# Issuing the store of the combine weights three weight pieces earlier

### What is the reference?

```python
logits = x @ router_w.T + expert_bias[None, :]
probs = sigmoid(logits)
top_w, top_idx = top_k(probs, 8)
top_w = top_w / (sum(top_w) + 1e-9) * 2.5
combine = zeros((T, 160)).at[arange(T)[:, None], top_idx].set(top_w)
h1 = silu(einsum('th,eih->eti', x, w_gate))        # x: 256 tokens x 128 on a core
h1w = h1 * combine.T[:, :, None]
routed = einsum('eti,ehi->th', h1w, w_down)
shared = silu(x @ w_gate_shared.T) @ w_down_shared.T
```

### What does the change do?

Of the 17 weight pieces (numbers 0 to 16 of the load order) that SyncE issued ahead of the store of the combine weights, 14 stay ahead of it and three stand behind it, between the store and the wait for its landing. The number of pieces and bytes, and all that the other engines do, are the same.

```diff
-BEFORE_C = 17
-BESIDE_C = 0
+BEFORE_C = 14
+BESIDE_C = 3
```

### What did one profiled run look like?

One profiled execution on the slowest core, in us unless ns is written; L12 is line 12 of the kernel. 1 busy time (PEld: TensorE's weight loads), 2 busy tenths in 40 slices (PEclk: granted clock), 3 DMA queues, 4 the chain that ended last, 5 costly groups with the idle time before them and its releaser, 6 DMA issues.

```text
span 92.5 us, 1857 instructions; the slowest of 8 cores (90.2 to 92.5 us)
## 1 busy us (share of the span) xinstructions
PE 86.7 (94%) x668; PEld 71.0 (77%) x668; DVE 76.0 (82%) x141; ACT 64.9 (70%) x122; POOL 15.6 (17%) x48
## 2 busy tenths in 40 slices
PE   5989999999999999999999799999999999997880
PEld 3657857889869977778898488888889898885670
DVE  4296889998968999999009999999999999999531
ACT  2388579879899899999960497979977884040410
POOL 7099935990300000000000000000000000000000
PEclk9999999999999999999999999999999999999999
DMA  1898999999899999791289998989999886810001
GB/s 21 224 192 227 262 329 309 285 340 358 269 296 298 280 335 340 221 364 46 35 335 280 267 230 273 321 331 321 285 365 337 252 213 200 211 67 0 0 0 57
DMA packets 7817, 21.68 MB, mean 234 GB/s; under 512 B 1089, under 2 KB 2818, under 8 KB 7810
## 3 DMA queue, kind: packets, MB, share of 16 engines
q1 hardware_dynamic: 7664, 21.45, 76.6%
q10 hardware_dynamic: 146, 0.13, 0.4%
HBM read 21.31 MB, written 0.26 MB: 233 GB/s over the span
## 4 chain that ended last, share of the span: by engine, by line
DMA 44%; DVE 29%; issue 10%; SPq 7%; PE 5%; ACT 1%; DVEq 0%
DMA wg<-w_dram 31%; DVE s_all L808 14%; DVE g_l L816 7%; DMA combine<-cT 7%; DMA c_all<-combine 6%; DVE wg L627 4%; DVE wd_l L627 3%; PE bank L1069 2%; ACT g_h L597 1%; PE bank L855 1%; PE bank L856 1%; PE bank L857 1%; SPq L327 1%; SPq L326 1%; SPq L324 1%
## 5 line engine op out<-in xcount | busy, mean ns | idle before, releaser
L808 DVE TENSOR_TENSOR s_all<-s_all,c_all 128x1024 f32<-128x1024 f32 x16 | 19.5, 1225 | 4.8 <-DMA c_all<-combine 4.8
L581 ACT ACTIVATE s_all<-bank 128x512 f32<-128x512 f32 x40 | 21.9, 612 | 1.7 <-PE bank L857 1.3
L855 PE MATMUL bank<-x_h,wg 128*128 128x256 f16 x80 | 21.9, 273 | 0.7 <-DVE wg L627 0.7
L857 PE MATMUL bank<-x_l,wg 128*128 128x256 f16 x80 | 21.8, 273 | 0.0
L856 PE MATMUL bank<-x_h,wg 128*128 128x256 f16 x80 | 21.8, 273 | 0.0
L597 ACT ACTIVATE g_h<-s_all 128x1024 f16<-128x1024 f32 x10 | 10.6, 1063 | 13.2 <-DVE s_all L808 13.1
L1069 PE MATMUL bank<-s_all,wd 128*128 128x256 f32 x80 | 18.9, 379 | 0.0
L1069 PEld LDWEIGHTS bank<-s_all,wd 128*128 128x128 f32 x80 | 14.5, 190 | 1.7
L816 DVE SCALAR_TENSOR_TENSOR g_l<-s_all,g_h 128x1024 f16<-128x1024 f32 x10 | 12.2, 1224 | 1.1 <-ACT g_h L597 1.1
L855 PE MATMUL bank<-g_h,wd_h 128*128 128x256 f16 (+1 forms) x40 | 10.5, 267 | 0.8 <-DVE g_l L816 0.8
L627 DVE SCALAR_TENSOR_TENSOR wg<-wg 128x1024 f16<-128x1024 f32 x9 | 11.0, 1221 | 0.0
(11 more groups left out here) (271 smaller groups left out, 132.1 us busy)
## 6 DMA issues: line engine op xcount, KB each, us to landing
c_all<-combine SPq DMA_DIRECT2D x16, 512.0 KB, 7.0
wg<-w_dram SPq DMA_DIRECT2D x10, 512.0 KB, 7.1
wd<-w_dram SPq DMA_DIRECT2D x10, 512.0 KB, 7.8
s_all<-mats_dram SPq DMA_DIRECT2D x4, 128.0 KB, 4.8
s_all<-mats_dram SPq DMA_DIRECT2D x1, 385.0 KB, 5.9
rsd<-rsgT_dram SPq DMA_DIRECT2D x1, 288.0 KB, 7.5
s_all<-mats_dram SPq DMA_DIRECT2D x1, 256.0 KB, 5.3
res<-x_dram SPq DMA_DIRECT2D x1, 192.0 KB, 3.2
```

Source lines behind the costliest of these rows:

```text
L581: a(s_slot(quad, duo % 2 * 2 * T, 2 * T), U[duo % URING][:], ACT.Silu, scale=1.0 / ES).then_inc(s["s_done"], 1)
L808: e.tensor_tensor(s_slot(quad), s_slot(quad), c_all[:, k % CRING], ALU.mult).then_inc(s["gm"], 1)
L855: mm(dst, lh, rh, start=start, stop=False)
L857: return mm(dst, lh, rl, start=False, stop=stop)
```

### What were the times without the change?

| | before |
|---|---|
| measured time, median of 3 | 94.77 us |
| the profiled execution's own time | 94.56 us |
| span of its slowest core (core 5) | 92.5 us |
| spans of the eight cores | 90.2 to 92.5 us |
| busy PE / DVE / ACT | 94% / 82% / 70% of the span |
| granted TensorE clock, core 5 | 1.000 |
| issue to landing, median: `c_all<-combine` / `wg<-w_dram` / `wd<-w_dram` | 7.0 / 7.1 / 7.8 us |
| DMA moved | 21.68 MB, 234 GB/s in the mean |

### What was expected?

TensorE's own work was taken to bound the expert stage, with VectorE's wait counting only where it makes TensorE wait. Removing TensorE's 1.5 us of waits on the slowest core gave 94.77 - 1.5 = 93.3 us, range 92.3 to 94.7.

### Did it help?

The kernel now needs 1.3% less time.

The changed kernel takes 92.81 us (median of six runs, 92.57 to 93.17), beside 94.23 us for the kernel before in the same six rounds (93.86 to 95.74). The ratio is 0.987, 95% interval [0.983, 0.991]: 1.3% faster, clear of noise, and not by over 2%. The runs also lie closer together, 0.6 us apart; those of the kernel before lie 0.9 us apart, but for one slower execution of 95.74 us.

What follows compares the result with a forecast made beforehand.

Steps and rivals of the forecast that it cites:

- The store goes 3.5 us earlier: Store of the combine weights on core 5: issued behind the fourteenth piece at about 33.5 us instead of 36.98.
- It takes 6.0 us to land, as before: Store's issue to landing on core 5: 6.0 us as before, so the first load back is issued at about 39.5 us.
- The first load back takes the median of 6.9 us: First load of combine weights, core 5: 6.9 us instead of 5.6, landing at 46.4 us, 2.2 us earlier than before.
- VectorE's wait falls to 2.6 us: VectorE's only idle stretch on core 5, up to 48.64 us: falls from 4.78 us to about 2.6 us.
- TensorE can turn at most its 1.5 us of waits into time: Expert stage of core 5: of the 2.2 us earlier landing, TensorE gains at most its waits, 0.8 + 0.7 = 1.5 us.
- The end cannot come down much below 93.3 us: End of the kernel: the fastest cores already lack little work, so 93.3 us is nearly the lowest time.
- The other side: Loads back share the queue with three pieces: first takes 9.7 us, lands at 49.2, 0.6 us later; time 95.4 us.
- The three pieces behind the store only slip: Weight pieces behind the store: slip a microsecond or two at most; needed many quads later, so nothing waits for them.

### Why was the prediction right?

The forecast was 93.3 us, from 94.77, within a range of 92.3 to 94.7, and the change measured 92.81 us. What bounded the kernel, TensorE's own work, was named rightly, and the main steps were right in kind, but most of the sizes were off. The forecast gain of 1.5 us met a measured one of 1.4 us (94.23 to 92.81 us), and that closeness is partly luck: the size of the gain came from one profiled execution, whose slowest core had in truth lost more than 1.5 us but which was itself slower (94.56 us) than the median of six runs. The time itself came out 0.5 us lower than forecast because the three runs it was counted from had a median 0.5 us above that of the six.

The cause, as shown: the loads of the combine weights land earlier, and TensorE no longer runs out of work because of them. Behind the copy of the combine weights into `cT0` TensorE has 57.5 us of work up to the end of the kernel. After the change all eight cores take 57.5 us from that copy, although VectorE still waits 0 to 2.4 us for its loads; before, they took 57.5 to 59.5 us, with waits of 2.2 to 4.8 us. With the round trip of the combine weights taken out altogether the kernel took 92.99 us, no less than with the change, and with 1.3 us of idle matmuls added to the changed kernel it took 94.20 us, 1.4 us more. So the gain is what the late loads had cost TensorE on the slower cores, and it is used up.

*The store goes 3.5 us earlier, because only the weight pieces of 512 KB issued ahead of it held it back.* Right: it was issued at 33.1 to 33.7 us, as soon as its data was there, instead of 35.5 to 37.4 us; on the slowest core of the kernel before it went at 33.22 instead of 36.98 us, 3.8 us earlier.

*It takes 6.0 us to land, as before.* Too long: 3.9 us on that core and 4.3 us in the mean of the cores, where it had taken 5.9. The sixteenth and seventeenth piece no longer stood right ahead of it. What stands behind the store matters little: with both ahead and three pieces behind it took 6.0 us in the mean, with only fourteen pieces ahead 4.3 us with three pieces behind and 3.6 to 3.9 us with none.

*The first load back takes the median of 6.9 us, as the last pieces are in flight; VectorE's wait falls to 2.6 us.* The direction was right, and the load was slower than thought on most cores (7.5 us in the mean from issue to `weigh`, VectorE's multiplication by the combine weights that it is for, and 8.2 us on the now slowest core; 4.6 us before). On the slowest core of the kernel before, for which the figures were made, it was not: the `weigh` started 6.4 us after the issue with no wait at all, where 2.6 us had been expected. In the mean the two misses, of the store and of the load, offset each other: the first `weigh` came 1.6 us earlier in the mean (45.2 instead of 46.8 us), though the load was issued 4.5 us earlier, and VectorE's wait for loads fell from 3.4 to 1.4 us in the mean. The Trainium skill, "DMA: Bandwidth & Descriptors", section "Queues, rings and completion order", says that each DMA engine takes the descriptors of a ring in ring order. The trace agrees as far as it goes: a load issued at 37.89 us behind three pieces of 512 KB was used at 46.07 us, as soon as it was there.

*TensorE can turn at most its 1.5 us of waits into time.* This term was too small. The slowest core of the kernel before (core 5) lost 59.46 - 57.49 = 1.97 us. TensorE's starts on it show the rest (timeline of the kernel before):

```profile
50.91 0.27 PE L857 MATMUL bank<-x_l,wg 128*128 128x256 f16 x1
51.14 0.27 PE L855 MATMUL bank<-g_h,wd_h 128*128 128x256 f16 x1
51.25 0.27 PE L856 MATMUL bank<-g_h,wd_l 128*128 128x256 f16 x1
...
52.34 0.27 PE L857 MATMUL bank<-g_l,wd_h 128*128 128x256 f16 x1
53.33 0.28 PE L855 MATMUL bank<-x_h,wg 128*128 128x256 f16 x1 [0.71 <-DVE wg L627]
...
82.05 1.89 PE L1069 MATMUL bank<-s_all,wd 128*128 128x256 f32 x8
84.42 0.27 PE L855 MATMUL bank<-g_h,wd_h 128*128 128x256 f16 x1 [0.48 <-DVE g_l L816]
...
85.73 1.89 PE L1069 MATMUL bank<-s_all,wd 128*128 128x256 f32 x8
87.91 0.22 PE L855 MATMUL bank<-g_h,wd_h 128*128 128x128 f16 x1 [0.28 <-DVE g_l L816]
```

The 256-column fp16 matmuls start every 0.11 us, but each is shown 0.27 us long. From 52.34 to 53.33 are 0.99 us, so 0.88 us were lost, not 0.71; from 50.91 to 51.14 another 0.12 us were lost that the waits don't list at all. The two stops near the end are 2.37 us from start to start where the same core of the changed kernel has 1.73 (0.64 us), and 2.18 where it has 1.86 (0.32 us). Together that is 0.88 + 0.12 + 0.64 + 0.32 = 1.96 us. The Trainium skill, "Perfetto Trace Analysis", section "Tensor Engine Instruction (MATMUL, LD_WEIGHTS)", says that the end which the profiler reports for a matmul is an estimate, computed from the instruction's size and an SBUF delay. This case fits that, by the overlap of 0.16 us of each such row with the next.

*The end cannot come down much below 93.3 us, as the fastest cores lack little work.* Right in kind, with the floor 0.5 us lower. It could have been worked out from the trace of the kernel before: its core without a loss took 57.49 us from the copy, the latest copy of any core started at 33.20 us, and the execution took 94.56 - 92.5 = 2.1 us more than the longest span, which adds up to 92.8 us. The core that had lost most ended 2.2 us earlier, 0.2 us of which is an earlier copy; but the slowest core is now the one whose copy came last (33.34 us), so the longest spans of the profiled executions differ by 1.7 us, 92.5 - 90.8.

*The other side: the loads behind the pieces could take 9.7 us and land later than before.* It did not come true with the store early: the slowest first load took 8.9 us, up to the latest first `weigh` at 46.24 us. Later landings came with the store left late and three pieces behind it: first `weigh` at 48.3 to 49.6 us, and 95.50 us, though the load took only 6.8 us in the mean, as it was issued no earlier than before.

*The three pieces behind the store only slip; nothing waits for them.* Nothing did: TensorE shows no wait ahead of the last step. But the forecast gave them no worth of their own, and there it fell short. The store behind fourteen pieces with nothing beside it took 94.26 us (three pieces behind the first four loads, ratio 1.005) or 93.86 us (pieces singly behind later loads, ratio 0.999). On the slowest cores the DMA engines then stood largely still for 4 us (busy share 0.06 and 0.25 at 36 to 40 us), were full from there on, and the wait for loads came back at 56 us or at 69 to 72 us. That the one comes from the other fits both runs and was not isolated. The late store with three pieces beside it was slower, ratio 1.016. Of the orders tried, only those with an earlier store and pieces behind it gained: three pieces gave 0.987, the last piece alone 0.993.

### What carries over to other kernels?

- Where data makes a round trip through memory, issue its store the moment the data is ready, and put independent transfers behind it that fill the time to its landing. They delay the loads back (7.5 instead of 4.6 us here), but with none a wait came back later behind a full queue, and with a late store they only delay.
- Before you price a removed wait, find the floor of the engine that works on meanwhile: here the span less one early event was the same on all cores (57.5 us) once the wait was short enough, and any further cut was worth nothing.
- Read what TensorE lost from start to start of its matmuls, not from listed waits: three waits listed at 0.7, 0.5 and 0.3 us, and one not listed, were worth 1.96 us.

### What did the runs show of the hardware?

- The first 512 KB load took 4.6 us in the mean to the operation that used it with nothing issued between the store and it, and 7.5 us behind three pieces; on one core the fifth load, issued behind four loads and three pieces, took 11.5 us. The 128 KB store took 5.9 us in the mean with two pieces issued right ahead of it, and 4.3 us without them.
- How late a wait falls counts in what it costs: 2.4 us at 44 to 46 us cost nothing, 1.8 us at 69 and 72 us cost 0.9 us; on other cores of that run 1.0 us at 71 us cost nothing, and 1.3 us at 72 us, with 0.2 us at 49 us, cost 0.3 us. On the core with 1.8 us, VectorE in between had been stopped by ScalarE four times (0.2 to 0.4 us each); whether this is why its reserve was smaller there was not tried.
- The spread between executions shrank where the loads no longer held up TensorE: the kernel before took 92.99 to 94.35 us in 20 of its 25 runs (up to 96.29 us in the other five), the changed one 92.57 to 93.17 us in six, and the one with the round trip taken away 92.92 to 93.11 us in four. But with the store late and three pieces behind it, where VectorE waited longest, four runs lay within 95.37 and 95.52 us, so a long wait does not by itself spread the runs; what does was not tried.
